# Slot matmuls of the edge groups by rank and page, spread over the partitions one step later

### Which function is being tuned?

```python
h = jnp.maximum(_layernorm(x, axis=-1), 0.0)
x = x + gin(h, edge_attr_64, src, dst)      # mean over edges of h[src] + edge features, two batch norms
h = jnp.maximum(_layernorm(x, axis=-1), 0.0)
x = x + edge_mlp(h, edge_index, edge_attr_8) # relu([h[src], h[dst], attr] W1 + b1) W2 + b2, summed by dst
h = jnp.maximum(_layernorm(x, axis=-1), 0.0)
x = x + sage_two_layers(h, src, dst)        # mean of h[src] by dst, twice
h = jnp.maximum(_layernorm(x, axis=-1), 0.0)
x = x + gcn(h, edge_index)                  # degree-normalised sum of (h W)[src] by dst
```

### Which lines change?

In `cells_setup`, for each group:
- the 168 matmuls of L1022 become 21, one per tile, whose weights are both value planes side by side (64 columns) and whose moving operand is the whole page one-hot (100 columns). They sum into a new PSUM area `ps_cells` of 64 partitions (plane, rank) by 100 pages;
- the 84 matmuls of L1028 become 21, of 32 weight columns by 16 moving columns, into a new PSUM area `ps_spots`;
- ScalarE copies both areas to SBUF as bf16 (`cells_b`, `spots_b`) and increments `s_taken`;
- in the next body TensorE spreads them over the partitions with 8 matmuls: four with the constant `both_b` (64 rows by 32 columns, which also adds the two planes), four with a part of the identity, into `ps_slot`, and increments `s_spread`;
- ScalarE copies `ps_slot` to `slot_dst` and `spilled` one body later than before, ahead of its wait for `s_mats`;
- TensorE and ScalarE run one more body at the end, and VectorE makes `both_b` in the first block.
Of 361 matmuls a group 159 are left. VectorE's, SP's and GpSimd's parts of the body are as before.

```diff
--- before.py
+++ after.py
@@ -809,10 +809,12 @@
             lows = [room(CAP // 2).bitcast(BF16)[0:WINDOWS, :] for _ in range(2)]
             low_rows = [room(WINDOWS * CAP // 2).bitcast(BF16) for _ in range(2)]
             rows = [room(CELL_ROW) for _ in range(4)]
+            cells_b, spots_b, both_b = (room(n).bitcast(BF16) for n in (PAGES // 2, 8, CAP // 2))
             assert at[0] <= ARENA
             ps_rank = ps_all[:, 0:2560].rearrange("p (b n) -> p b n", n=512)
             ps_sums = ps_all[:, 2560:2560 + 4 * PAGES + CELL_TILES]
             ps_low, ps_slot = ps_all[0:WINDOWS, 3072:3072 + CAP], ps_all[:, 3584:3584 + SLOT_TILES + 4]
+            ps_cells, ps_spots = ps_all[0:2 * CAP, 3072 + CAP:3072 + CAP + PAGES], ps_all[0:CAP, 3328:3328 + 16]
             at_over = 4 * PAGES
 
             def rank_tiles(lo, hi):
@@ -858,6 +860,8 @@
                     dve.wait_ge(s_const, 6)
                     link(nc.vector.scalar_tensor_tensor(out=rank_b, in0=ident[:, :], scalar=MARK, in1=upper_f,
                                                         op0=ALU.mult, op1=ALU.add))
+                    link(nc.vector.tensor_tensor(both_b[0:2 * CAP, :], same_b[0:2 * CAP, 0:CAP], same_b[0:2 * CAP, CAP:2 * CAP],
+                                                 ALU.add))
                     link(nc.vector.tensor_reduce(low, nat, AX.X, ALU.min))
                     link(nc.vector.tensor_reduce(high, nat, AX.X, ALU.max))
                     link(nc.vector.tensor_scalar(low, low, 7, None, ALU.logical_shift_right))
@@ -872,8 +876,8 @@
             s_target = sem("s_c_target")
             s_cell, s_sums, s_summed, s_prefix, s_top, s_over, s_rank, s_rank_hot, s_slots = (sem(f"s_c_{n}") for n in (
                 "cell", "sums", "summed", "prefix", "top", "over", "rank", "rank_hot", "slots"))
-            s_spot, s_spot_int, s_spot_hot, s_mats, s_lows, s_row, s_hot = (sem(f"s_c_{n}") for n in (
-                "spot", "spot_int", "spot_hot", "mats", "lows", "row", "hot"))
+            s_spot, s_spot_int, s_spot_hot, s_mats, s_lows, s_row, s_hot, s_taken, s_spread = (sem(f"s_c_{n}") for n in (
+                "spot", "spot_int", "spot_hot", "mats", "lows", "row", "hot", "taken", "spread"))
             s_lows_out, s_out = sem("s_c_lows_out"), [sem(f"s_c_out{k}") for k in range(4)]
             s_low_rows = [sem(f"s_c_low_rows{k}") for k in range(2)]
 
@@ -1007,30 +1011,36 @@
                                         before[:, b * PAGES:b * PAGES + WINDOWS].unsqueeze(1).to_broadcast(
                                             [P, end - lo, WINDOWS]), start=False, stop=True, skip_group_check=True)
                             last.then_inc(s_prefix, 1)
+                        if within(it, r, -2, step):
+                            hold(pe, s_taken, g0 + (r - 1))
+                            if within(it, r, -3, step):
+                                hold(pe, s_row, g0 + (r - 2))
+                            for j in range(4):
+                                nc.tensor.matmul(ps_slot[j * CAP:(j + 1) * CAP, 0:SLOT_TILES], both_b[0:2 * CAP, :],
+                                                 cells_b[0:2 * CAP, :].rearrange("p (q j) -> p j q", j=4)[:, j, :],
+                                                 start=True, stop=True, skip_group_check=True)
+                            for j in range(4):
+                                last = nc.tensor.matmul(ps_slot[j * CAP:(j + 1) * CAP, SLOT_TILES:SLOT_TILES + 4],
+                                                        same_b[0:CAP, 0:CAP], spots_b[0:CAP, j * 4:(j + 1) * 4],
+                                                        start=False, stop=True, skip_group_check=True)
+                            last.then_inc(s_spread, 1)
                         if within(it, r, -1, step):
                             k, cells = (r - 1) % 2, cell_of[(r - 1) % 4]
                             hold(pe, s_slots, g0 + r)
                             hold(pe, s_spot_hot, g0 + r)
-                            if within(it, r, -2, step):
-                                hold(pe, s_row, g0 + (r - 1))
                             for t in range(CELL_TILES):
                                 nc.tensor.matmul(ps_low, cells[:, t, 0:WINDOWS], slots[k][:, t, 0, :],
-                                                 start=(t == 0), stop=(t == CELL_TILES - 1))
+                                                 start=(t == 0), stop=True, skip_group_check=True)
                             for t in range(CELL_TILES):
-                                for v in (1, 2):
-                                    for j in range(4):
-                                        nc.tensor.matmul(
-                                            ps_slot[j * CAP:(j + 1) * CAP, 0:SLOT_TILES], slots[k][:, t, v, :],
-                                            cells[:, t, :].rearrange("p (q j) -> p j q", j=4)[:, j, :],
-                                            start=(t == 0 and v == 1), stop=True, skip_group_check=True)
+                                nc.tensor.matmul(ps_cells, slots[k][:, t, 1:3, :].rearrange("p v r -> p (v r)"),
+                                                 cells[:, t, :], start=False, stop=True, skip_group_check=True)
                             for t in range(CELL_TILES):
-                                for j in range(4):
-                                    last = nc.tensor.matmul(
-                                        ps_slot[j * CAP:(j + 1) * CAP, SLOT_TILES:SLOT_TILES + 4], low_hot[k][:, t, :],
-                                        spot_of[k][:, t, j, :], start=False, stop=True, skip_group_check=True)
+                                last = nc.tensor.matmul(ps_spots, low_hot[k][:, t, :],
+                                                        spot_of[k][:, t, :, :].rearrange("p j v -> p (j v)"),
+                                                        start=False, stop=True, skip_group_check=True)
                             last.then_inc(s_mats, 1)
 
-                    over_cells(pe, body, 1, 1, step)
+                    over_cells(pe, body, 1, 2, step)
 
                 @block.scalar
                 def _(act):
@@ -1045,17 +1055,20 @@
                             if within(it, r, -2, step):
                                 hold(act, s_spot, (g0 + r) * 4 - 4)
                             nc.scalar.copy(sums[(r + 1) % 2][:, lo:hi], ps_sums[:, lo:hi]).then_inc(s_summed, 1)
-                        if not within(it, r, -1, step):
-                            return
-                        hold(act, s_mats, g0 + r)
-                        if within(it, r, -3, step):
-                            hold(act, s_lows_out, (g0 + r) * 16 - 32)
-                        nc.scalar.copy(lows[(r - 1) % 2], ps_low).then_inc(s_lows, 1)
-                        nc.scalar.copy(slot_dst[:, bass.ds((g0 + (r - 1)) * SLOTS_OF, SLOT_TILES)], ps_slot[:, 0:SLOT_TILES])
-                        nc.scalar.copy(spilled[:, bass.ds((g0 + (r - 1)) * 4, 4)], ps_slot[:, SLOT_TILES:SLOT_TILES + 4]).then_inc(
-                            s_row, 1)
-
-                    over_cells(act, body, 1, 1, step)
+                        if within(it, r, -2, step):
+                            hold(act, s_spread, g0 + (r - 1))
+                            nc.scalar.copy(slot_dst[:, bass.ds((g0 + (r - 2)) * SLOTS_OF, SLOT_TILES)], ps_slot[:, 0:SLOT_TILES])
+                            nc.scalar.copy(spilled[:, bass.ds((g0 + (r - 2)) * 4, 4)],
+                                           ps_slot[:, SLOT_TILES:SLOT_TILES + 4]).then_inc(s_row, 1)
+                        if within(it, r, -1, step):
+                            hold(act, s_mats, g0 + r)
+                            if within(it, r, -3, step):
+                                hold(act, s_lows_out, (g0 + r) * 16 - 32)
+                            nc.scalar.copy(lows[(r - 1) % 2], ps_low).then_inc(s_lows, 1)
+                            nc.scalar.copy(cells_b[0:2 * CAP, :], ps_cells)
+                            nc.scalar.copy(spots_b[0:CAP, :], ps_spots).then_inc(s_taken, 1)
+
+                    over_cells(act, body, 1, 2, step)
 
                 @block.sync
                 def _(sp):
```

### What does the profiler show before the change?

The page is one execution under the profiler, slowest core; times in us unless marked ns, Lnnn a source line. Parts: engine busy times, 40 slices in busy tenths (PEclk is TensorE's granted clock), DMA queues, the critical chain, the costliest instruction groups (busy, mean ns, idle before and its releaser), DMA issues. The chain is left out here.

```text
span 10341.2 us, 263147 instructions
## 1 busy us (share of the span) xinstructions
PE 5394.1 (52%) x94327; PEld 4139.3 (40%) x94328; DVE 4747.4 (46%) x12946; ACT 1982.3 (19%) x3084; POOL 3376.8 (33%) x3400
## 2 busy tenths in 40 slices
PE   1333233333344444444444456666776668885886
PEld 1222222222233333333333355555454455664565
DVE  3333333333533333333333377777778751463156
ACT  1111111111211111111111100000443225433542
POOL 4666666665144444444444400000111100000000
PEclk7555555555655555555555567777798879996999
DMA  2221122211122222222222112223332124322432
GB/s 74 48 47 48 47 48 49 47 47 41 35 57 59 59 59 59 59 59 60 60 59 59 49 51 81 83 82 97 117 117 79 67 76 140 122 95 104 137 116 100
DMA packets 310309, 747.47 MB, mean 72 GB/s; under 512 B 85284, under 2 KB 110500, under 8 KB 307225
## 3 DMA queue, kind: packets, MB, share of 16 engines
q1 hardware_dynamic: 175524, 610.42, 18.1%
q0 software_dynamic: 107552, 114.03, 5.5%
q10 hardware_dynamic: 26656, 16.06, 0.5%
HBM read 601.52 MB, written 138.69 MB: 72 GB/s over the span
## 5 line engine op out<-in xcount | busy, mean ns | idle before, releaser
L556 POOL DMA_INDIRECT store<-table,store x3136 | 3071.9, 980 | 2623.4 <-DVE store L689 1660.9
L709 PE MATMUL ps_all<-store 128*128 128x65 bf16 (+1 forms) x18816 | 1493.5, 232 | 3027.6 <-issue 2705.8
L709 PEld LDWEIGHTS ps_all<-store 128*128 128x128 bf16 x18816 | 1094.1, 122 | 3386.0 <-issue 3382.8
L1216 PE MATMUL ps_all<-store 128*128 128x192 bf16 x13416 | 1505.6, 254 | 382.3 <-DVE turned L1223 175.5
L637 DVE TENSOR_TENSOR agg<-ps_all,agg 128x130 f32 (+1 forms) x392 | 113.7, 290 | 3128.2 <-PE ps_all L709 2361.0
L1286 ACT CAST store<-ps_all 128x768 bf16<-128x768 f32 x1350 | 1063.8, 799 | 1575.6 <-PE ps_all L1370 1526.3
L1216 PEld LDWEIGHTS ps_all<-store 128*128 128x128 fp8e4 x13416 | 1074.9, 100 | 722.1 <-issue 698.7
L1312 DVE TENSOR_SCALAR store<-lanes,turned 128x256 fp8e4<-128x256 bf16 x4275 | 1138.2, 347 | 26.9 <-DVE turned L1308 21.8
L1244 POOL DMA_INDIRECT store<-table_b,spill_row x225 | 297.1, 1320 | 2277.8 <-PE ps_all L1370 2119.7
L731 PE MATMUL ps_all<-wide,store 128*128 x9408 | 538.1, 241 | 458.1 <-DVE store L644 413.3
L731 PEld LDWEIGHTS ps_all<-wide,store 128*128 128x128 bf16 x9408 | 505.4, 131 | 490.0 <-issue 489.8
(11 more groups left out here) (229 smaller groups left out, 5405.6 us busy)
## 6 DMA issues: line engine op xcount, KB each, us to landing
store<-pairs_d SPq DMA_DIRECT2D x150, 864.0 KB, 4.5
store<-in_dst_rows SPq DMA_DIRECT2D x196, 512.0 KB
pairs_d<-store SPq DMA_DIRECT2D x75, 864.0 KB, 4.0
store<-lows_d SPq DMA_DIRECT2D x75, 784.0 KB, 5.2
store<-in_edge_attr SPq DMA_DIRECT2D x196, 256.0 KB
store<-table,store POOLq DMA_INDIRECT x3136
store<-cells_d SPq DMA_DIRECT2D x114, 392.0 KB
turned<-cells_d SPq DMA_DIRECT2D x111, 392.0 KB
```

What stands on the lines that cost most here:

```text
L556: nc.gpsimd.indirect_dma_start(rows_f[:, g % SLOTS, j, :], None, table, bass.IndirectOffsetOnAxis(ap=src[:, g * TILES + j:g * TILES + j + ...
L709: last = nc.tensor.matmul(ps_pair[r % 2][:, b * width:(b + 1) * width], onehot[r % 2][b][:, j, :], value[r][:, j, i, 0:width], start=(b == ...
L1216: last = nc.tensor.matmul(to, hot[:, half * P:(half + 1) * P], rows[:, q, :] if q < SLOT_TILES else spill, start=(q == 0), stop=True, skip ...
```

### What were the times without the change?

| | |
|---|---|
| median of 3 runs | 10334.19 us (10326.15 to 10350.14) |
| the profiled execution | 10342.89 us |
| its span, first to last instruction | 10341.2 us |
| mean granted TensorE clock of the span | 0.681 |
| busy: TensorE, weight load, VectorE, ScalarE, GpSimd | 52%, 40%, 46%, 19%, 33% |

### Did it help?

The kernel now needs 1.4% less time.

The changed kernel takes 10195.8 us (median of 4, 10190.6 to 10207.5), 0.9861 of the one before, 95% interval 0.9844 to 0.9879. A later comparison of the same two kernels gave 0.9856 (0.9838 to 0.9874). Forecast: 10205 us, range 10185 to 10260.

What follows compares the result with a forecast made beforehand. TensorE with its code-fetch stalls was taken to set the setup's pace, then VectorE at 13.75 us a step: -122.7 in the loop, -7 at the end, +0.2 make 10213.4 profiled, less 8.7 for the median: 10205 us, range 10185 to 10260.

Steps and rivals of the forecast that it cites:

- What the stalls are: TensorE's "issue" idle time in the edge-group setup is waiting for code fetched over and over; 317 us, 4.5 a group.
- (1): Removed from TensorE's chain: 252 slot matmuls a group, 2.3 us.
- (2): Added on TensorE: 21 wide matmuls 1.1 us, 21 spilled ones 0.8, 8 spreading ones 0.3; sum 2.2 (1.4 to 4.1).
- (3): TensorE's code falls from 722 to 318 instructions a group; 259 us of stalls go, 1.0 us a group stays for the loop jump.
- (4): ScalarE's two more copies, 0.2 us each, cost 0, covered by an engine 6% busy.
- (5): VectorE's one addition in the first block costs 0.2 us; one more body of spread and copies at the end, 0.
- What is late next: VectorE's own chain sets the setup's pace next, at 13.52 us a group; TensorE at 9.7 us fits under it.
- The 0.2 us on top of 13.52: Added per group for low rows coming late in a round's first group, giving a step of 13.75 us.
- The sum: The setup's 1133.4 us become 1010.7, -122.7; with the end and one addition -129.5, so 10213.4 us profiled, median 10205.
- -7 at the end: Saving behind the last L922, where the stage takes 35.9 us with stalls in its last groups: 7 us (0 to 9).
- The clock: TensorE's granted clock in the setup, 0.77 before, would go on falling; half a group at 1.2 GHz gives 12.9 us.
- The slower rival: Larger idle pieces keep TensorE at 1.2 GHz throughout, 16.0 to 18.2 us a group, 10412 us in all; chance 0.04.

Runs made afterwards that it cites:

- cells_only: The changed kernel with the 84 old matmuls of L1028 kept, so only the 168 slot matmuls are replaced; step 13.72 us, stage 1008.6 us.
- pad45: The changed kernel plus 45 dense dummy matmuls a group into an unused corner of PSUM; stage 1030.5 us.

### Why was the prediction right?

- **What the stalls are** (the supply of code, 3.5 us from packet to packet): right. Small code with all the old matmuls removes them, dummy code brings them back, they stand 128 matmuls apart, and those in the slot matmuls end when a packet has come.
- **(1), (2), the price of the matmuls.** The wide ones took 1.06 us (6625.80 to 6626.86), 50 ns each, as taken (1.1). The spilled ones about 25 ns each, 0.52 us, below my 0.8 and inside the bounds. The 8 spreading ones 0.24 us, taken 0.3. Together 1.8 us against 2.2. So my ground in (3) that none of the new ones is denser than 40 ns was wrong for the spilled ones and the spreading ones; it cost nothing, as the round is not fetched at all. Between the new shapes no idle time shows in the rows above.
- **(3), the jump.** I kept 1.0 us a group for it. It was 0, the better of the two cases named: the round is small enough to be kept. `cells_only` shows that it would have been hidden as well, `pad45` that it need not be.
- **(4), (5) and the deferral:** no cost showed; the three copies cost TensorE nothing, since they stand behind the low rows'.
- **What is late next:** VectorE, right, shown by the two 13.52 us steps to the hundredth and by taking 0.82 us off it.
- **The 0.2 us on top of 13.52:** the size was right (13.70 measured, 13.75 forecast), the reason wrong. I had put it down to late low rows behind a cold group with a jump. VectorE waited for no DMA at all. The 0.1 to 0.25 us lie inside VectorE's own chain in the looped bodies: it stands idle 0.36 us before L945 in the loop and 0.26 in the unrolled bodies. What in the loop costs this wasn't taken apart.
- **The sum.** -122.7 in the loop became -127.0: 71 steps at 0.05 us less are 3.6 of it. -7 at the end became -8.1. The profiled execution came 19 us below what the sum gave for it (10194.3 against 10213.4), and 13.5 of that is the time outside of the stage, over the 10 us that I had named as a sign of something unseen; it is no part of the reasoning, and where it comes from is open. I had also put the median 8.7 us below the profiled execution, and it stood 1.5 above. That the median came only 9 us below the forecast is two misses that nearly cancel, and so luck; the 127.0 and 8.1 us of the stage are not.
- **The clock.** Half of a group was assumed at 1.2 GHz; the group took 10.9 us, of which some 2.6 are the price of its slow first part (8.3 with my 6.5 for the old part at the full clock and 1.8 for the new). The slower rival stayed far away. (Its upper end was added up wrong: the new matmuls at my bound of 4.1 us are 7.1 at the lower clock and not 6, so 19.3 us and not 18.2; no chance hung on it.) Its rule from the Trainium skill ("TensorE: Matmul & The Clock Gate", section "HAM oscillation — how this bites in real kernels") describes what the rows show, a fall to the half rate in every group's idle time (0.50 granted at the start of the group behind 2.7 us idle); it cost nothing while TensorE has 3 us to spare.
- **The page "Runtime: NRT & Kernel Launch", section "Instruction fetch mechanics".** Its block of 256 instructions is what the counts show. That the fetch is hidden by the issue time does not hold for matmuls at 9 ns. Its size for TensorE's instruction memory, 128 KiB or 2048 instructions, is not the length of loop that is kept: 1500 instructions stayed, 1680 did not. But it isn't refuted either. A round that is fetched takes 1.4 to 2.4 packets more than its instructions fill (9 where 1680 fill 6.6, 13 where 2930 fill 11.5). By this, an estimate, a round of 1680 needs 9 blocks, and the page's size has room for 8; one of 1500 needs 7.3 to 8.3.

### What carries over to other kernels?

Where a trace calls TensorE's idle time "issue", look at the packets of its instruction queue in that stretch and count the matmuls between two stalls, and lay the ends of the stalls beside the ends of the packets: if the loop is fetched anew each round and its dense part runs through a packet faster than one comes, code is the bound, and fewer or wider matmuls, or a small hardware loop around the same ones, are worth the same. Then ask how large the next bound is before adding more: here the half of the change reaches VectorE's chain already, and the other half shows only at the end. Work moved to an idle engine pays if that engine leaves the busy one alone; ScalarE did, GpSimd did not.

### What did the runs show that I had not expected?

- The border between a loop round that is kept and one that is fetched lies between 1500 and 1680 instructions of TensorE, and beyond it the whole round is fetched: 9 packets a round at 1680 (135 in 15 rounds of the loop), and more than it fills (6.6), not the excess alone.
- A jump of a small loop whose code is kept costs TensorE 0.17 us (186 such gaps, 32.1 us in all).
- GpSimd's operation held up a 0.17 us operation of VectorE that began behind it for 3.0 us, while a large one that had begun ahead of it kept its time.
- The matmuls of 32 weight columns by 16 took 25 ns each although they all go to one column strip, 2.5 times the 10 ns of the four-strip ones, not four times.
